# A tree in a software pipeline, an expert output scattered by token, and extra matmuls in the last tail

**Trace summary.** The page is one execution under the profiler, slowest core; times in us unless marked ns, Lnnn a source line. Parts: engine busy times, 40 slices in busy tenths (PEclk is TensorE's granted clock), DMA queues, the critical chain, the costliest instruction groups (busy, mean ns, idle before and its releaser), DMA issues. The chain is left out here.

```text
span 3604.8 us, 73779 instructions
## 1 busy us (share of the span) xinstructions
PE 3125.4 (87%) x21419; PEld 2248.9 (62%) x21419; DVE 2834.2 (79%) x13532; ACT 2171.8 (60%) x5256; POOL 2374.8 (66%) x2411
## 2 busy tenths in 40 slices
PE   4645789999999999999999999999999999999763
PEld 3533566666666666666666666666666666666542
DVE  5747678888888888889888888888888888895323
ACT  1003566677677767667667666776677767666410
POOL 1034777777777777777777777777777777777203
PEclk9998899999999999999999999999999999999855
DMA  4111444444444444444444444444444544455212
GB/s 125 44 29 52 126 125 130 133 133 133 131 135 133 133 137 134 135 132 135 131 135 132 134 130 133 133 133 132 134 133 133 136 132 137 133 140 141 68 28 35
DMA packets 250077, 430.78 MB, mean 120 GB/s; under 512 B 81913, under 2 KB 83108, under 8 KB 248928
## 3 DMA queue, kind: packets, MB, share of 16 engines
q1 hardware_dynamic: 181088, 289.10, 27.0%
q0 software_dynamic: 68608, 137.08, 16.4%
HBM read 421.15 MB, written 5.24 MB: 118 GB/s over the span
## 5 line engine op out<-in xcount | busy, mean ns | idle before, releaser
L647 POOL DMA_INDIRECT mem<-in_kv_table,row_now x2048 | 2201.2, 1075 | 675.8 <-issue 598.6
L1720 PE MATMUL psD<-mem,weight 128*128 128x128 f32 x8192 | 1131.7, 283 | 23.7 <-ACT kv_tok L1402 20.5
L1720 PEld LDWEIGHTS psD<-mem,weight 128*128 128x128 f32 x8192 | 1033.5, 194 | 168.2 <-issue 59.8
L1382 ACT ACTIVATE weight<-psF 128x512 f32<-128x512 f32 x1024 | 618.5, 604 | 585.0 <-PE psF L1714 582.0
L1712 PE MATMUL psF<-mem,pick 128*128 128x512 bf16 x3072 | 835.4, 381 | 0.0
L1311 ACT ACTIVATE mem<-mem,w_now 128x128 f32<-128x128 f32 x1024 | 354.9, 403 | 126.9 <-DMA mem<-in_kv_table,row_now 88.9
L1714 PE MATMUL psF<-mem,forbid_b 128*128 128x512 bf16 x1024 | 390.6, 381 | 37.7 <-ACT mem L1375 37.7
L1712 PEld LDWEIGHTS psF<-mem,pick 128*128 128x128 bf16 x3072 | 301.2, 99 | 136.3 <-issue 3.5
L1375 ACT ACTIVATE mem<-psH,lowest 128x512 bf16<-128x512 f32 x512 | 352.5, 688 | 0.0
L1375 ACT ACTIVATE mem<-psA,lowest 128x512 bf16<-128x512 f32 x512 | 351.9, 687 | 0.7 <-PE psA L1703 0.7
L975 DVE TENSOR_TENSOR mem<-mem 128x1024 f32<-128x1024 f32 (+2 forms) x384 | 297.3, 774 | 7.4 <-ACT mem L1311 5.2
(11 more groups left out here) (398 smaller groups left out, 5544.0 us busy)
## 6 DMA issues: line engine op xcount, KB each, us to landing
mem<-in_kv_dense SPq DMA_DIRECT2D x1024, 256.0 KB
mem<-in_kv_table,row_now POOLq DMA_INDIRECT x2048
mem<-in_L_tok_leaf_ids SPq DMA_DIRECT2D x4, 2048.0 KB, 10.6
mem<-in_L_tok_op_ids SPq DMA_DIRECT2D x4, 896.0 KB, 9.8
slots_x<-hid SPq DMA_DIRECT2D x4, 320.0 KB, 4.0
ex_in<-slots_x SPq DMA_DIRECT2D x8, 160.0 KB, 2.9
slots_y<-mem SPq DMA_DIRECT2D x8, 160.0 KB, 2.2
mem<-in_L_ffn_w SPq DMA_DIRECT2D x16, 64.0 KB, 2.1
```

Of the source, the lines that this page charges most:

```text
L647: pool.indirect_dma_start(out=got[:, h, k, :], out_offset=None, in_=t["kv_table"], in_offset=bass.IndirectOffsetOnAxis(ap=row_now[:, q, c: ...
L1382: A.activation(weight[:, a % RING, :], score_banks[a % 2], ACT.Exp).then_inc(weighed, 1)
L1720: mm = T.matmul(psD[:, head(h)], weight[:, a % RING, head(h)], table[:, a % SLOTS_T, h, :], start=(a == 0 and h == 0), stop=(a == TILES - ...
```

**Old kernel.**

| what | us |
| --- | --- |
| measured, median of 3 | 3605.17 |
| the profiled execution | 3606.6 |
| its span in the trace | 3604.8 |
| tree: first leaf matmul to roots masked | 39.54 to 225.74 |
| last tail: first matmul of the tail to the last scatter's issue | 3403.34 to 3458.88 |
| experts: first map of the first to the end of the last second map | 3465.91 to 3546.31 |
| from there to the end of the span | 58.5 |
| TensorE busy, whole span | 3125.4 (87%) |
| VectorE busy, whole span | 2834.2 (79%) |

**Computes.**

```python
# L0_tok: 2048 structures, each a binary tree of 8 leaves and 7 operators
h = layer_norm(comp_emb[leaf_ids], gamma, beta)
while h.shape[1] > 1:                       # 8 -> 4 -> 2 -> 1
    n = h.shape[1] // 2
    cat = concat([op_emb[op_ids[:, off:off + n]], h[:, 0::2], h[:, 1::2]])
    h = layer_norm(cat @ W_bin + b_bin, gamma, beta)
    off += n
out = root[struct_indices] where struct_indices > 1, else 0
...
# L1_ffn: top-1 routing, E = 8 experts of C = 640 rows
idx = argmax(probs); prb = probs[idx]; pos = place of the token among those of its expert
buf[idx, pos] = x                            # dropped where pos >= C
hmid = relu(buf @ w1 + b1); ybuf = hmid @ w2 + b2
y = nan_to_num(ybuf[idx, min(pos, C - 1)] * (prb * (pos < C)))
h = h + y
```

**Patch.** Four parts.

1. Tree: all rounds are unrolled. The leaf one-hots have two buffers and those of the operators one for each round, in places that other tensors use later. ScalarE makes the operator one-hots (relu(1 - (id - row)^2)) and copies the leaf level out of PSUM, so VectorE normalises from SBUF, with two wide operations in place of one small one for each node. TensorE takes the rounds in a pipeline: leaf level of s, middle level of s-1, top level of s-2.
2. Routing: a scattered row carries two more columns, the token's number and its weight. `y_rows` has one row for each token and is zeroed at the start.
3. Experts: the loop is unrolled; VectorE adds the bias, weights and mends the rows of one expert in `weigh_y`; GpSimd scatters them by token with 5 indirect DMAs. At the end four plain DMAs load them in order and VectorE adds them to `hid`.
4. `awake(n)`: n matmuls whose result nobody reads, after steps of the last tail (6 or 12 each), 34 before and 6 after the first expert's transposes.

```diff
+WARM, AWAKE = 34, 6
-        slots_x = nc.dram_tensor("slots_x", [SLOTS, D], ...)
-        slots_y = nc.dram_tensor("slots_y", [SLOTS, D], ...)
+        slots_x = nc.dram_tensor("slots_x", [SLOTS, D + 2], ...)
+        y_rows = nc.dram_tensor("y_rows", [NB * P, D], ...)
...
# sync engine
-            with sp.Fori(1, SROUNDS) as s:
-                sp.wait_ge(leaf_hot_ready, s * 2)
+            for k in range(4):
+                sp.dma_start(y_rows...[k], empty_rows[:, 0:NB // 4, 0:D]).then_inc(zero_filled, 16)
+            for s in range(1, SROUNDS):
+                sp.wait_ge(leaf_hot_ready, s)
                 load_leaf_ids(s)
-                sp.wait_ge(op_hot_ready, s * 2)
+                sp.wait_ge(op_hot_ready, s * 2 - 1)
                 load_op_ids(s)
...
-                    store_y(e)
+            sp.wait_ge(y_scattered, 16 * NE * ETILES)
+            for g in range(YGROUPS):
+                sp.dma_start(y_tok[:, g * YB * D:(g + 1) * YB * D],
+                             y_rows.rearrange("(p b) d -> p (b d)", p=P)[...]).then_inc(y_loaded[g], 16)
...
# gpsimd
-            pool.wait_ge(ey_stored, 16 * NE)
-            for b in range(NB):
-                pool.indirect_dma_start(out=y_tok[:, b * D:(b + 1) * D], out_offset=None, in_=slots_y, ...)
+            for e in range(NE):
+                pool.wait_ge(ey_ready, e + 1)
+                for j in range(e * ETILES, (e + 1) * ETILES):
+                    pool.indirect_dma_start(out=y_rows, out_offset=bass.IndirectOffsetOnAxis(ap=slot_ids[:, j:j + 1], axis=0),
+                                            in_=ex_y[:, j, :], ...).then_inc(y_scattered, 16)
...
# vector: normalise_level(s, k), the tree's order, and the experts
+                if k == 0:
+                    dve.wait_ge(raw_ready, s + 1)
+                    src = raw
...
+                st.seq(V.tensor_tensor(dst, src, cast_cols(mean[:, 0:n, 0], D), ALU.subtract))
+                i = V.tensor_tensor(dst, dst, cast_cols(root[:, 0:n], D), ALU.mult)
...
+            leaf_one_hot(1)
+            for s in range(SROUNDS + 2):
+                if s < SROUNDS:
+                    normalise_level(s, 0)
+                if s + 2 < SROUNDS:
                     leaf_one_hot(s + 2)
+                if 0 < s <= SROUNDS:
+                    normalise_level(s - 1, 1)
+                if s > 1:
+                    normalise_level(s - 2, 2)
...
+            def weigh_y(e, q):
...
+                st.seq(V.tensor_tensor(y, (psE, psH)[q]..., rows_n(eb2[:, q, :], ETILES), ALU.add))
+                st.seq(V.tensor_tensor(y, y, cast_cols(slot_probs[...], D), ALU.mult))
+                for k, (op, x, value) in enumerate(FIXES):
+                    st.seq(...compare flat into y_bad...)
+                    st.seq(V.copy_predicated(flat, y_bad.bitcast(I32), y_fill[:, k, :]))
+                st.restart()
+                V.memset(tick_dve[:, 0:1], 0.0).then_inc(ey_ready, 1)
...
             for g in range(YGROUPS):
-                dve.wait_ge(y_gathered[g], 16 * YB)
...
+                dve.wait_ge(y_loaded[g], 16)
+                V.tensor_tensor(hid[:, c], hid[:, c], y_tok[:, c], ALU.add).then_inc(out_ready, 1)
...
# tensor
+            for s in range(2, SROUNDS + 2):
+                if s < SROUNDS:
+                    leaf_level(s)
+                if s - 1 < SROUNDS:
+                    upper_level(s - 1, 1)
+                upper_level(s - 2, 2)
...
+            def awake(n):
+                for _ in range(n):
+                    T.matmul(psF[:, 0:512], ident_b[:, :], causal[:, :, :].rearrange("p h t -> p (h t)"), start=True, stop=True)
...
             def tail(b):
+                end = AWAKE if isinstance(b, int) and b == NB - 1 else 0
...
+                awake(end)          # after S1, P1T, ATT1, HK, RO, H2, KK, XM
+                awake(2 * end)      # after KVR and SG
...
+            awake(WARM)
             transpose_x(0, 0)
+            awake(AWAKE)
```

More of the change, by code:

```diff
@@ L144, in tower @@
         root_table = nc.dram_tensor("root_table", [NSTRUCT, D], F32, kind="Internal").ap()
-        slots_x = nc.dram_tensor("slots_x", [SLOTS, D], F32, kind="Internal").ap()
-        slots_y = nc.dram_tensor("slots_y", [SLOTS, D], F32, kind="Internal").ap()
+        slots_x = nc.dram_tensor("slots_x", [SLOTS, D + 2], F32, kind="Internal").ap()
+        y_rows = nc.dram_tensor("y_rows", [NB * P, D], F32, kind="Internal").ap()
         mem = sb("mem", [P, H, TOPK, P])
@@ L229, in tower @@
         leaf_hot = lend(P, 2, NLEAF, SP, dt=BF16)
-        op_hot = lend(OPV, NOPS, SP, dt=BF16)
+        op_hot_first = lend(OPV, NOPS, SP, dt=BF16)
         roots = lend(P, NSTRUCT // P, D)
@@ L291, in tower @@
         nodeT = [weight[:, 0:2, :].rearrange("p q (n t) -> p (q n) t", t=P), kv_tok]
-        zeros = hid[:, 0:SLOTS * D // P // 4]
+        empty = hid[:, 0:SLOTS * (D + 2) // P // 4]
+        empty_rows = empty.rearrange("p (r d) -> p r d", d=D + 2)
         row_now = sb("row_now", [P, 2, GH * TOPK], I32)
@@ L331, in tower @@
         slot_s = sb("slot_s", [P, 1], I32)
-        slot_g = sb("slot_g", [P, NB], I32)
-        keep = sb("keep", [P, NB])
+        token_id = sb("token_id", [P, NB])
+        slot_ids = sb("slot_ids", [P, NE * ETILES], I32)
+        slot_probs = sb("slot_probs", [P, NE * ETILES])
         lent[0] = 3 * NB * D
@@ L345, in tower, with borrowed @@
         y_tok = memf[:, 0:NB * D]
-        y_bad = memf[:, NB * D:2 * NB * D]
-        y_fill = memf[:, 2 * NB * D:3 * NB * D]
+        y_bad = memf[:, NB * D:NB * D + ETILES * D]
+        y_fill = memf[:, 2 * NB * D:2 * NB * D + 3 * ETILES * D].rearrange("p (k c) -> p k c", k=3)
+        def borrowed(space, n):
+            flat = space if len(space.shape) == 2 else space.rearrange("p a b -> p (a b)")
+            return flat[:, 0:n * SP // 2].bitcast(BF16).rearrange("p (n t) -> p n t", n=n)
+        leaf_hot_parts = [[[leaf_hot[:, c, k * 4:k * 4 + 4, :] for k in range(2)] for c in range(2)],
+                          [[borrowed(x[:, :, :], 4) for x in pair] for pair in ((prob, probT), (kvT, prob1T))]]
+        op_hot_parts = [[op_hot_first], [borrowed(hid[0:OPV, 3 * SP // 2:], 5), borrowed(sim[0:OPV, :, :], 2)],
+                        [borrowed(weight[0:OPV, 2:4, :], 4), borrowed(qT[0:OPV, :, :], 2), borrowed(val[0:OPV, :], 1)],
+                        [borrowed(vo[0:OPV, :], 2), borrowed(q1T[0:OPV, :, :], 2), borrowed(ex[:, :, :], 2), borrowed(xT[0:OPV, :, :], 1)]]
+        raw = hot[:, 0:STILES * LEVELS[0] * D].rearrange("p (a d) -> p a d", d=D)
         psA = ctx.enter_context(nc.psum_tensor("psA", [P, 512], F32))
@@ L425, in tower @@
         eh_psum, eh_ready = sem("eh_psum"), sem("eh_ready")
-        ey_psum, ey_ready, ey_stored = sem("ey_psum"), sem("ey_ready"), sem("ey_stored")
-        y_gathered = [sem(f"y_gathered{g}") for g in range(YGROUPS)]
+        ey_psum, ey_ready, y_scattered = sem("ey_psum"), sem("ey_ready"), sem("y_scattered")
+        y_loaded = [sem(f"y_loaded{g}") for g in range(YGROUPS)]
         dve_last, out_ready, out_stored = sem("dve_last"), sem("out_ready"), sem("out_stored")
@@ L490, in _ @@
             for k in range(4):
[L491 to L493 removed]
+                sp.dma_start(slots_x.rearrange("(a p r) d -> a p (r d)", a=4, p=P)[k], empty).then_inc(zero_filled, 16)
+            for k in range(4):
+                sp.dma_start(y_rows.rearrange("(a p r) d -> a p r d", a=4, p=P)[k],
+                             empty_rows[:, 0:NB // 4, 0:D]).then_inc(zero_filled, 16)
+            for s in range(1, SROUNDS):
+                sp.wait_ge(leaf_hot_ready, s)
                 load_leaf_ids(s)
[L495 removed]
+                sp.wait_ge(op_hot_ready, s * 2 - 1)
                 load_op_ids(s)
@@ L498, in _ @@
             sp.dma_start(root_table.rearrange("(s p) d -> p s d", p=P), roots[:, :, :]).then_inc(root_stored, 16)
-            sp.wait_ge(zero_filled, 64)
+            sp.wait_ge(zero_filled, 128)
             def load_table(b, a):
@@ L543, in _ @@
                     e = i * 2 + q
-                    sp.wait_ge(exT_psum, e + 1)
+                    sp.wait_ge(exT_ready, e * 2 + 2)
                     load_x(e + 2, q)
@@ L548, in _ @@
                     sp.wait_ge(ey_ready, e + 1)
-                    store_y(e)
                     load_second_map(e + 2, q)
-            for e in (NE - 2, NE - 1):
-                sp.wait_ge(ey_ready, e + 1)
-                store_y(e)
+            sp.wait_ge(y_scattered, 16 * NE * ETILES)
+            for g in range(YGROUPS):
+                sp.dma_start(y_tok[:, g * YB * D:(g + 1) * YB * D],
+                             y_rows.rearrange("(p b) d -> p (b d)", p=P)[:, g * YB * D:(g + 1) * YB * D]).then_inc(y_loaded[g], 16)
             out_rows = out.rearrange("b t d -> t b d")
@@ L559, in _ @@
             sp.wait_ge(out_stored, 16 * YGROUPS)
-            sp.wait_ge(zero_filled, 64)
-            sp.wait_ge(ey_stored, 16 * NE)
+            sp.wait_ge(zero_filled, 128)
```

(161 more changed lines are left out.)

38 lines of the change are left out of this document (9 added, 29 removed).

**Predicted.** It took the serial chain before and after the batch loop to set the time: 3605 - 40 (tree) - 66 (experts), tail nothing, gives 3499 with the clock up, 3530 with it down; weighing both, 3504 us, range 3485 to 3538.

**After the run.** New time over old: 0.9776, so faster.

The changed kernel takes 3523.69 us (median of 4 runs, 3521.7 to 3528.2) against 3604.76 us before (3602.56 to 3608.16): ratio 0.9776, 95% interval 0.9759 to 0.9793, so 2.2% faster. The profiled execution has a span of 3522.2 us against 3604.8.

A forecast was written before the change was run, and what follows sets the result against it.

The forecast's parts named there:

- the two cases that the forecast gave: Experts: 66 us less with TensorE's clock up (total 3499, chance 0.65), about 35 less with it down (total 3530).
- 40 us less: Tree, ahead of the batch loop: end near 185 us instead of 226.
- The steady state: Tree: TensorE does a round's three levels in about 31 us, VectorE's share is about 26 us.
- a round's one-hots as ready ahead: Tree: with one-hots ready ahead, TensorE needs about 31 us a round, where a round took 45.7.
- the clock is up or it is down: Experts: extra matmuls raise the clock and float32 matmuls hold it, 5.6 us an expert; at 0.50 they keep 80 us.
- the term: Experts, clock up: 5.5, weighing 3.8, eight times 6.2 for scatters, landing 2, loads, sums and stores 12: about 73 us.
- the rows that it names: Profile rows cited for the experts: the same matmuls take 1.73 us at clock 1.00 and 3.69 at 0.50.
- doubted that float32 matmuls can hold it: Experts: dense float32 work at 0.50 did not raise the clock in 75 us; whether it holds it is open.
- net nothing: Tail: some 5 us won at the higher clock, against bursts in 0.6 us gaps and 3 us for the 34 matmuls.
- keeps its work: Batch loop: its work is unchanged, so what is won outside it should reach the end.
- the way to a slower kernel that the forecast named: Batch loop: wider scattered rows or VectorE's extra copy lengthen each of 32 batches by 4 us, about 3630; slower 0.02.

**Why the prediction was right, and where it was not.**

The forecast was 3504 us with a range of 3485 to 3538, chance of faster 0.96; 3523.7 was measured. Direction and range held. The time lies between the two cases that the forecast gave, 3499 with TensorE's clock up in the experts and 3530 with it down, because the clock was up for the first experts and down for the others. That is a third case, which the forecast did not have, so that a number between the two fits the result is luck. Its own chances for the two cases, 0.65 and 0.35, give 3510 us and not the 3504 it states.

**The main cause of the gain** is that work in series outside the batch loop got shorter, at three places. With the rewritten tree alone the kernel took 3572.7 us (its four runs spread over 16 us) against 3607.1: 34 us. Tree and experts' rows together, without extra matmuls, took 3538.8 against 3606.6: 68 us, so the rows (weighted and scattered in the experts' loop in place of 32 gathers of 1.25 us and a weighting behind them) give the other 33 us; in the traces the stretch from the first map of the first expert to the end went from 138.9 to 103.7 us by them. The extra matmuls add the rest: the changed kernel has 3523.7 against 3604.8, a ratio of 0.9776 instead of 0.9811, which is 13 us.

**Tree: the forecast said 40 us less, 35 us were measured.** Its end was put near 185 us and is at 190.3 (188.0 to 193.1 in the profiled executions of the other kernels that have it). The steady state came out as said: TensorE's round of leaf, middle and top levels was put at 31 us and takes 32. The filling was wrong: it counted a round's one-hots as ready ahead, but in the first rounds TensorE stood 13.5 us between the first and the second leaf level. ScalarE had to write the second round's operator one-hots before it could copy the first leaf level out of PSUM, and their ids came late, behind four new stores that fill `y_rows`; in the kernel with the tree alone, which lacks these stores, their load was issued 4.6 us earlier and TensorE stood 8.8 us.

**Experts: the step that failed is "the clock is up or it is down".** The forecast said first map to end 73 us with the clock held, about 104 without. Measured were 85.8 us. The clock held for 27 us, in which four experts took 5.75 or 6.25 us each; it fell in the fifth, which took 8.9, and after it an expert took 10.04. With no extra matmuls at all the stretch took 103.7 us, so that case was sized rightly. With the clock held to the last expert, by four unread matmuls in each expert or by an earlier load, it took 77.0 and 77.2 us; GpSimd's scatters set the pace there, as said, but 4 us of the term were missing. By the trace of the first of these two kernels the 40 scatters took 1.35 us each instead of 1.25, which is 4 us, the first one started 11.3 us after the first map instead of 9.3, and the end behind the last took 12 us instead of 14. The forecast's 5.6 us for an expert at the high clock came close to the 5.75 measured, but the rows that it names do not give it: they are 16 matmuls of the attention, and their ratio (1.73 to 3.69 us) would make 4.7 us of 10.

**Why the clock fell** was not foreseen at all. The forecast doubted that float32 matmuls can hold it. They can: with the extra matmuls put into the kernel before, all eight experts ran at 1.00 (one in 5.75 us, 3574.5 us in all, 32 us less than before). What let it fall in the changed kernel is a wait that the change itself made. Weighing and mending stretched VectorE's part behind an expert's second map from 0.5 to about 4 us; the sync engine waits for its end before it loads the next second map, and the load of x stands behind that in its queue, so TensorE waited 0.95, 0.41 and 1.07 us, and the clock fell within the last of these. With that one semaphore moved ahead of the weighing, TensorE waited for no load, the clock held, and the kernel took 3515.0 us, with not one matmul added. Four more bf16 matmuls in each expert but the last, the wait in the sync engine's queue left as it was, did as much (3515.1 us).

The Trainium skill, in "TensorE: Matmul & The Clock Gate", section "HAM oscillation — how this bites in real kernels", describes a kernel in which waits for DMA between tiles throttle the clock again. The runs agree in kind: waits for a load were enough. They were shorter here (0.41, 0.95 and 1.07 us) than the ones that the page of the Trainium skill describes. The same page of the Trainium skill, in "Part 1: The HAM clock gate (the "warmup" mystery)", has it that "the default state is throttled, and activity releases the throttle". Here that holds for the unread bf16 matmuls and not for the experts' float32 ones: float32 matmuls that kept TensorE busy 20.0 of 20 us left the clock at 0.50 for the whole of the experts (some 80 us in the kernel before), and the measurement decides.

**Tail: the forecast said net nothing, the stage grew by 4.2 us.** It set some 5 us of gain from a higher clock against the bursts of unread matmuls between the tail's steps and 3 us that the 34 ahead of the first transposes might cost. The price of the bursts was real: in this timeline of the changed kernel ScalarE's copy is ready at 3411.33, and the matmuls that need it start at 3413.51, when six unread ones have run at the low clock.

```profile
3410.82 2.77 PE L1651 MATMUL psF<-causal,ident_b 128*128 128x512 bf16 x6
3411.06 0.27 ACT L1286 ACTIVATE h2T<-psE 64x128 f32<-64x128 f32 x1 [8.37 <-PE psE L1877]
3413.51 1.22 PE L1882 MATMUL psE<-h2T,wkf 64*128 64x128 f32 x4
```

The gain was mostly not there: the clock was at 1.00 in parts of the tail only (0.71 and 0.66 on average in the two windows from 3380 to 3420). Without the tail's bursts that stage is 63.7 us instead of 66.8, and the 34 matmuls ahead of the experts raise the clock alone. With no extra matmuls anywhere it is 62.9 us.

**Batch loop: that it "keeps its work"** held to 1.7 us between the two profiled executions. The wider rows and the extra copy on VectorE cost nothing that can be seen, so the way to a slower kernel that the forecast named did not come about. Across the eight kernels, one profiled execution of each, the stretch from the tree's end to the last tail lies between 3176.6 and 3189.7 us.

**What to carry to other kernels.**

When the clock of TensorE matters in a stretch, look at what ends its short waits there: a wait of one microsecond for a load, made by an unrelated semaphore ahead of it in a queue, cost the last four experts 3 to 4 us each. Raise the clock once, right ahead of the stretch and in a gap that exists anyway, and keep unread matmuls out of short gaps on a serial chain. When a pipeline is built, follow its first two rounds by hand: there the new producers (here ScalarE's one-hots and their ids) stand ahead of a copy that the next stage waits for.

**What the runs showed of the hardware that was not expected.**

- Work that did not raise the clock held it. In the kernel before with the extra matmuls, the experts' float32 matmuls kept it at 1.00 for 45 us with TensorE 94 to 97% busy; without these they left it at 0.50 for 80 us with TensorE 100% busy. Without the tail's bursts, the 34 bf16 matmuls of 512 columns began at 0.50 and ended at 1.00.
- TensorE's clock fell inside waits of about 1 us: 1.07 us in the changed kernel, 1.01 us in the one without the tail's bursts. In the kernel before with the extra matmuls it fell in the last expert, about 1 us behind a wait of 0.97 us for ScalarE.
- The granted clock of the first part of a trace is to be read with care. The windows up to 150 us of the changed kernel show 1.00, yet eight transposes take the same there as later at 0.50 (timeline; the first at 1.00 by the windows, the second at 0.50). Four transposes of the same shape, at 125.18, take 1.11 us, as the experts' do at 0.50 (1.11); at 1.00 those take 0.66.

```profile
115.00 1.97 PE L1596 MATMUL psF<-ident,mem 128*128 128x128 f32 x8
...
161.15 1.97 PE L1596 MATMUL psF<-ident,mem 128*128 128x128 f32 x8
```

- Three kernels have the same batch loop, and in one profiled execution of each it took 3177.6, 3179.4 and 3189.7 us. The 12 us between them are nearly what the extra matmuls bring in the changed kernel (13 us), so single executions do not settle a difference of this size.
